# A vision tower layer: half of the attention heads normalised with features on the partitions, by way of DMA

### Which function is being tuned?

```python
logits = jnp.einsum('bhqd,bhkd->bhqk', q, k) / math.sqrt(HEAD_DIM)
attn = jax.nn.softmax(logits, axis=-1)
vals = jnp.einsum('bhqk,bhkd->bhqd', attn, v)
vals = vals.transpose(0, 2, 1, 3).reshape(B, S, EMBED_DIM)
h = jnp.einsum('bse,oe->bso', vals, w_out) + b_out
# then: h = h + retention(layernorm(h)); h = h + ffn(layernorm(h))
```

### What does the change do?

For the first two of the four groups of each batch element, `oT` is no longer transposed. The value matrix now holds values and ones interleaved, so that in `pv_ps` and `oT` value rows stand on even partitions and copies of the sum on odd ones. SyncE's queue moves the 64 value rows of `oT` into one half of `moved` (features on partitions), and one sum row of each head into `dense` (128 partitions x 16); seven steps after the move VectorE takes the reciprocals there. Two further DMAs put them into `rows` and spread each head's row over its 16 feature partitions in `sums`. At step 50 of the batch element VectorE multiplies `moved` by `sums` (NM); the high and low parts of VT0 come from `moved`, with no transposition. The other two groups go the old way, with `vals` half as wide and VT1 alone. The slots of many stages in `AT`, `AT_LAST` and `END`, the list `VALUES_BEHIND` (6, 10 to 2, 6, 10) and the number of matmuls that warm TensorE up a second time (`WARM_AGAIN`, 8 to 4) are changed with it.

```diff
+MOVED = NG // 2
+OVER_LAG, NORMAL, MOVES = 7, 50, [0, 4, 9]
-VALUES_FIRST, VALUES_BEHIND = (), (6, 10)
+VALUES_FIRST, VALUES_BEHIND = (), (2, 6, 10)
-WARM, WARM_AGAIN = 9, 8
+WARM, WARM_AGAIN = 9, 4
...
# stages
-        if step >= GS + NR_LAG and (step - NR_LAG) % GS == 0 and (step - NR_LAG) // GS - 1 < B * NG:
-            out.append((t, "NR", (step - NR_LAG) // GS - 1, WHOLE))
+        n = (step - NR_LAG) // GS - 1
+        if (step - NR_LAG) % GS == 0 and 0 <= n < B * NG and n % NG >= MOVED:
+            out.append((t, "NR", n, WHOLE))
+        if it >= 0 and t == NORMAL:
+            out.append((t, "NM", it, WHOLE))
...
# SyncE
+                for late, kind in enumerate(MOVES):
+                    n = (step - kind - PV_LAG) // GS
+                    if not 0 <= n < B * NG or (step - kind - PV_LAG) % GS != GS - 1 or n % NG >= MOVED:
+                        continue
+                    b, g = n // NG, n % NG
+                    if late == 0:
+                        sp.wait_ge(o_ready, n + 1)
+                        if b:
+                            sp.wait_ge(s_rows, 16 * (MOVED * (b - 1) + g + 1))
+                            sp.wait_ge(v_low, b)
+                        sp.dma_start(dense[:, g, :], oT[1:P:32, :]).then_inc(s_dense, 16)
+                        sp.dma_start(moved[P // 2 * g:P // 2 * (g + 1), :], oT[0:P:2, :]).then_inc(v_moved, 16)
+                    elif late == 1:
+                        sp.wait_ge(s_over, MOVED * b + g + 1)
+                        if b:
+                            sp.wait_ge(s_spread, 16 * b)
+                        sp.dma_start(rows[HG * g:HG * (g + 1), :], dense[:, g, :]).then_inc(s_rows, 16)
+                    elif g == MOVED - 1:
+                        sp.wait_ge(s_rows, 16 * MOVED * (b + 1))
+                        if b:
+                            sp.wait_ge(v_normal, b)
+                        sp.dma_start(sums[:, :], repeat(rows[:, :].rearrange("p (a s) -> p a s", a=1), 1, HD)).then_inc(s_spread, 16)
...
# TensorE
-                if name in ("VT0", "HT0", "HU0"):
+                if name in ("HT0", "HU0"):
...
+                elif name == "VT1":
+                    if begin:
+                        wait_drained(pe, ("NR", NG * b + NG - 1))
+                    for q in range(QT):
+                        if mine(q, QT):
+                            last = nc.tensor.transpose(o[:, q * P:(q + 1) * P], vals[:, q, :], ident)
...
# ScalarE
-                    if n:
+                    if n and (n - 1) % NG < MOVED:
+                        moves = MOVED * ((n - 1) // NG) + (n - 1) % NG + 1
+                        act.wait_ge(s_dense, 16 * moves)
+                        act.wait_ge(v_moved, 16 * moves)
+                    elif n:
                         wait_full(act, ("NR", n - 1))
                     nc.scalar.copy(oT[:, :], pv_ps[:, :]).then_inc(o_ready, 1)
...
# VectorE
-                    vlink(nc.vector.reciprocal(rsum[:, :, :], o[:, :, :, HD]))
+                    vlink(nc.vector.reciprocal(rsum[:, :, :], o[:, :, :, 1]))
...
+                elif name == "NM":
+                    dve.wait_ge(v_moved, 16 * MOVED * (b + 1))
+                    dve.wait_ge(s_spread, 16 * (b + 1))
+                    nc.vector.tensor_tensor(moved[:, :], moved[:, :], sums[:, :], ALU.mult).then_inc(v_normal, 1)
...
+                    if name == "VT0":
+                        nc.vector.tensor_tensor(low[:, ft, :], moved[:, :], high[:, ft, :], ALU.subtract).then_inc(v_low, 1)
+                        return
...
+                n = (step - OVER_LAG - PV_LAG) // GS
+                if 0 <= n < B * NG and (step - OVER_LAG - PV_LAG) % GS == GS - 1 and n % NG < MOVED:
+                    moves, g = MOVED * (n // NG) + n % NG + 1, n % NG
+                    dve.wait_ge(s_dense, 16 * moves)
+                    nc.vector.reciprocal(dense[:, g, :], dense[:, g, :]).then_inc(s_over, 1)
...
# GpSimd
-                        nc.gpsimd.tensor_tensor(vaug[:, :, heads, 0:HD],
+                        nc.gpsimd.tensor_tensor(vaug[:, :, heads, 0:2 * HD:2],
```

### Where does the old version spend its time?

One profiled execution on the slowest core, in us unless ns is written; L12 is line 12 of the kernel. 1 busy time (PEld: TensorE's weight loads), 2 busy tenths in 40 slices (PEclk: granted clock), 3 DMA queues, 4 the chain that ended last, 5 costly groups with the idle time before them and its releaser, 6 DMA issues. The chain is left out here.

```text
span 448.5 us, 7619 instructions
## 1 busy us (share of the span) xinstructions
PE 416.7 (93%) x2783; PEld 225.6 (50%) x2783; DVE 323.6 (72%) x688; ACT 251.2 (56%) x440; POOL 85.9 (19%) x89
## 2 busy tenths in 40 slices
PE   8999999999999998999999898998999888997597
PEld 3562233246665463345665464334666424584473
DVE  6798787887579892877569893789578842656662
ACT  6467677776553658575653658574344686421141
POOL 4580036034320040033330030011000020100120
PEclk9999999999999999999999999999999999999699
DMA  6717031050000400160000500140000000000011
GB/s 216 201 47 289 1 97 48 27 163 1 2 0 16 129 3 0 49 187 2 1 1 3 140 2 1 46 130 15 1 0 4 1 1 1 0 1 1 2 48 49
DMA packets 18525, 21.63 MB, mean 48 GB/s; under 512 B 2860, under 2 KB 17336, under 8 KB 18232
## 3 DMA queue, kind: packets, MB, share of 16 engines
q1 hardware_dynamic: 18488, 21.13, 16.0%
HBM read 6.31 MB, written 2.10 MB: 19 GB/s over the span
## 5 line engine op out<-in xcount | busy, mean ns | idle before, releaser
L968 ACT ACTIVATE probs<-st_ps 128x512 f32<-128x512 f32 x256 | 146.1, 598 | 105.2 <-PE st_ps L505 103.9
L1276 DVE TENSOR_REDUCE negmax<-mx_ps 128x1 f32<-128x512 f32 x256 | 165.7, 682 | 52.8 <-PE mx_ps L505 52.0
L505 PE MATMUL mx_ps<-kr,qr 96*128 96x512 bf16 x256 | 98.3, 386 | 6.1 <-DVE negmax L1276 4.2
L505 PE MATMUL st_ps<-qr,kr 98*128 98x512 bf16 x256 | 96.9, 381 | 1.8 <-ACT probs L968 1.4
L505 PE MATMUL pv_ps<-probs,vaug 128*32 128x512 f32 x512 | 71.1, 604 | 0.0
L505 PEld LDWEIGHTS mx_ps<-kr,qr 96*128 96x128 bf16 x256 | 25.3, 99 | 89.9 <-DVE negmax L1276 63.7
L505 PEld LDWEIGHTS st_ps<-qr,kr 98*128 98x128 bf16 x256 | 24.8, 98 | 16.4 <-ACT probs L968 9.7
L1361 POOL TENSOR_TENSOR grs<-gvar,mhalf 128x2 f32<-128x2 f32 x4 | 2.8, 691 | 113.1 <-DVE gvar L1172 113.1
L1330 POOL TENSOR_TENSOR vaug<-vstage,fpack 128x512 f32<-128x512 f32 x8 | 10.2, 1279 | 72.1 <-PE pv_ps L505 72.1
L1304 POOL TENSOR_TENSOR rstd<-rstd,mhalf 128x2 f32<-128x2 f32 x16 | 11.4, 711 | 57.7 <-DVE rstd L1020 57.7
L505 PEld LDWEIGHTS pv_ps<-probs,vaug 128*32 128x32 f32 x512 | 12.8, 108 | 18.0 <-issue 15.2
(11 more groups left out here) (306 smaller groups left out, 719.8 us busy)
## 6 DMA issues: line engine op xcount, KB each, us to landing
qr<-split SPq DMA_DIRECT2D x48, 128.0 KB, 2.4
kr<-split SPq DMA_DIRECT2D x48, 128.0 KB, 2.4
hid<-weights SPq DMA_DIRECT2D x1, 1920.0 KB, 9.8
hn<-xt SPq DMA_DIRECT2D x3, 512.0 KB, 3.6
out_dram<-hn SPq DMA_DIRECT2D x6, 256.0 KB
rpack<-rest SPq DMA_DIRECT2D x1, 1223.0 KB, 5.6
hid<-front_weights SPq DMA_DIRECT2D x3, 256.0 KB, 4.2
h<-xt SPq DMA_DIRECT2D x1, 512.0 KB, 5.2
```

What stands on the lines that cost most here:

```text
L505: return nc.tensor.matmul(o, a, b, start=start, stop=stop, skip_group_check=check)
L968: nc.scalar.activation(probs[:, kt % 2, j, :], st_ps[:, step % 2, :], ACT.Exp).then_inc(exp_done, 1)
L1276: nc.vector.tensor_reduce(negmax[:, n % 2, m % GS:m % GS + 1], mx_ps[:, m % 2, :], AX, ALU.max, negate=True).then_inc(max_done, 1)
```

### What were the times without the change?

| | before |
|---|---|
| time, median of 3 runs (lowest to highest) | 450.86 us (450.44 to 451.55) |
| the profiled execution: its time; its span | 450.27 us; 448.5 us |
| TensorE matmuls busy | 416.7 us (93%) |
| VectorE busy | 323.6 us (72%) |
| ScalarE busy | 251.2 us (56%) |
| GpSimd busy | 85.9 us (19%) |
| longest waits of TensorE's weight loads, 60 to 378 us: for VectorE's `negmax` | 47.7 us in 75 waits |
| `oT` copies (one for each group of 16 steps) | 16, first at 48.9, last at 375.6 us |

### What was expected?

TensorE was taken to set the pace (busy 303.67 of 318.00 us), VectorE next. Of 5.3 us saved by removing 48 transposes, 3.7 us was taken, giving about 447.1 us; 8 in 10 between 443.5 and 451.0 us.

### Did it help?

The kernel now needs 0.63% less time.

The changed kernel takes 449.14 us (median of 8 runs, 447.12 to 450.54) beside 451.81 us for the kernel before in the runs beside it: ratio 0.9937, 95% interval 0.9915 to 0.996, so 2.8 us faster (0.0063 x 451.8). The execution that was profiled is the slowest of the eight, 450.54 us with a span of 448.7 us, hardly different from the 448.5 us of before; where it lost and won has to be read by stage.

A forecast was written before the change was run, and what follows sets the result against it.

The forecast's parts named there:

- The gain where TensorE paces: Mostly in the attention loop: 48 transposes at 0.11 us leave TensorE, 5.3 us, of which 3.7 us was taken as gain.
- the moved slots: Other stages' new places: together with four fewer warm-up products, worth less than a microsecond.
- The room for the DMA work: Between DMA issue and the waiting VectorE instruction: seven steps of about 1.3 us, 9 us; a like transfer lands in 2.4 us.
- the strongest way to the other side: VectorE stands at twelve new DMA waits, 0.8 us each: 9.6 us against 3.7 gained, about 456.8 us; slower by over 0.3%: 0.12.
- TensorE's clock: Between 60 and 378 us, where the change acts: full granted clock, with no loss to the clock in the sum.
- 0.5 us less: VectorE net: loses reciprocal and product pairs, 5.4 us; gets eight reciprocals, 2.1 us, and four products, 2.8 us.
- The VT0 subtraction: On VectorE: stays with another source, no change of time counted; the 128x512 subtraction there takes 0.7 us.

### Why the prediction held, and where its steps missed

The forecast was 447.1 us, 3.7 us faster, with a range of 443.5 to 451.0 us; the kernel took 449.14 us, 2.8 us faster by the ratio. Direction and range held. The main cause of the gain is the one forecast, 12 transposes of each batch element off TensorE, but only together with the new places (slots) of the other stages: with the transposes replaced by the DMA way and the slots as before the kernel took 451.48 us, 1.0011 of the time before, and with the new slots and all transposes kept 451.53 us, 1.0006. Three terms were mis-sized, and they partly cancel: the gain behind the first batch element was larger than taken, and a wait for a DMA and a lower clock, both put at nothing in the sum, took the difference back. That the total came so near is in part luck.

In what follows the profiled span is cut at `oT` copies that stand at the same place of the loop in every kernel: the opening, the first, second and third batch element, and the rest.

**The gain where TensorE paces.** The prediction priced the 48 transposes at 0.11 us each, 5.3 us, and took 3.7 of it; it held the moved slots to be worth less than a microsecond together with the shorter warm-up. From the second batch element on, where 40 of the 48 transposes stood (4.4 us at that price), the changed kernel is 5.74 us shorter (1.43 + 1.37 + 2.94). Neither part does that alone. With the DMA way in the old slots these stretches were 3.38 us shorter, with the new slots and all transposes 0.40 us; with nine of the twelve transposes left out of the kernel before, and nothing added, 1.84 of 3.3 us came back. The slots alone are indeed worth under a microsecond; the step that failed is pricing them apart from the transposes. Once these are gone, the new slots are worth 2.4 us there (5.74 - 3.38), 2.0 us more than without. With the nine left out, part of TensorE's freed time became idle time, as the prediction expected of some: in the second batch element 0.69 us less busy made the stretch 0.32 us shorter. Which of the moved slots pay, no run separates.

**The room for the DMA work.** Two DMAs behind the move of the values bring the reciprocals of the sums to their places; the second one spreads 8 rows over 128 partitions, and a product on VectorE (NM) waits for it. The prediction said that a like transfer lands in 2.4 us and that seven steps are 9 us, so VectorE would not wait; it named VectorE's stand at its twelve new waits as the strongest way to the other side, at 0.8 us each. The eight reciprocals never waited, and the move of the values landed in 2.6 us where 2.4 were taken. But both sizes failed for the spread. It took 7.15 us from issue to the product (78.09 to 85.24 us); and 9 us for seven steps goes by the mean step of the whole loop, while in the first batch element, with little other work between the steps, VectorE came to the product 4.8 us after the issue (in the second it came 12.4 us after, and did not wait). It stood 2.36 us. Putting that one product eight steps later, in the first batch element alone, made this stretch 2.27 us shorter and the kernel 445.94 us (ratio 0.9888 instead of 0.9937). This stand is the part of the loss that is shown. The longest stand, 3.40 us in the last batch element, cost nothing that the runs show: it begins at 366.36 us, behind the last maximum (done at 359.35 us), so TensorE has none left to wait for. With all products put later, and 0.5 us left of the 5.8 us of waits, the rest became no shorter (148.92 us for 148.42; the later products made each middle batch element 0.44 us longer, so a gain of that size could hide there). So neither "it has room" nor "0.8 us at each of twelve" was right: two stands in twelve, and one of them cost time.

The Trainium skill, DMA: Bandwidth & Descriptors, "Why a DMA increments its semaphore by 16 and not by 1", says that a DMA uses the largest number of engines up to 16 that divides the outermost dimension (of a size above one) on both of its sides. Here that is the 8 partitions of `rows`, so by that rule eight engines carry the spread. The trace agrees as far as it goes: the mean busy share of the 16 engines is 0.43 during the spread and 0.76 during the copies of the keys (rows in the last section).

**TensorE's clock.** The prediction counted the clock as full, as it was in the loop of before. The clock of the changed kernel, profiled once, falls in the first batch element too. The stages view of after, microsecond by microsecond:

```profile
58.00:59.00 1.00, 0.72 (x4) 0.11 (x2) 0.59 (x2) 0.24 (x1) 0.38 (x1) 1.00 0.09 8
59.00:60.00 1.00, 0.53 (x2) 0.11 (x2) 0.97 (x4) 0.35 (x1) 0.00 (x0) 1.00 0.00 0
60.00:61.00 1.00, 1.00 (x7) 0.63 (x6) 1.00 (x2) 0.89 (x2) 0.00 (x0) 1.00 0.06 16
61.00:62.00 1.00, 1.00 (x7) 0.14 (x6) 1.00 (x4) 0.81 (x2) 0.71 (x1) 0.69 0.03 4
62.00:63.00 1.00, 1.00 (x9) 0.18 (x8) 0.38 (x1) 0.60 (x1) 0.56 (x1) 0.50 0.02 4
```

The clock column goes from 1.00 to 0.50 (2.4 to 1.2 GHz) at about 61.4 us, behind two microseconds in which TensorE was busy for 0.72 and 0.53. Such a microsecond alone does not decide it: the kernel before was busy for 0.50 between 57 and 58 us, and its clock stayed at 1.00. All six profiled kernels with fewer transposes have a mean clock of 0.96 in the first batch element, the two with all of them 1.00; in five of the six it falls near 60 us, with the DMA way in the old slots at about 85 us, behind the stand at the product. The kernel before with nine of twelve transposes left out shows what that is worth:

```profile
49.15:94.57 45.42, 44.05 (x233) 13.80 (x232) 35.60 (x69) 32.32 (x58) 11.27 (x9) 0.96 0.20 54
```

It is 1.31 us longer there than the kernel before (44.11 us), with less work and no wait of a new kind. Whole executions leave it open how often the fall comes. Of the eight of the changed kernel two had a mean clock of 0.992 (447.12 and 449.52 us), three 0.989 (447.82 to 448.77 us) and three 0.985 (450.25 to 450.54 us). Of 37 of the kernel before, in two sets, 27 had 0.992 and one 0.985; but of twelve with all transposes and the new slots four were below 0.992 too (0.985 to 0.988), and the profiled execution with nine transposes left out shows the fall at a mean of 0.992. So the mean of an execution does not tell whether the clock fell in the first batch element, and with one profile of each kernel it is not shown that the missing transposes bring the fall; no run put other work in their place.

**VectorE.** The forecast was 0.5 us less; the page shows 0.5 us more (323.6 to 324.1). The product NM took 0.69 us and a reciprocal 0.24 us, as priced. The VT0 subtraction, held to stay as it was, took 1.12 us at two of its four places instead of 0.68: its operands now both lie in SBUF. The timeline of after, GpSimd and VectorE at the second and third of the four:

```profile
201.71 2.53 POOL L1403 TENSOR_TENSOR x_low<-hn,x_high 128x512 fp32r<-128x512 f32 x2 [0.69 <-ACT x_high L957]
203.68 1.12 DVE L1145 TENSOR_TENSOR z_low<-moved,z_high 128x512 fp32r<-128x512 f32 x1 [0.74 <-ACT z_high L950]
303.73 0.69 DVE L1145 TENSOR_TENSOR z_low<-moved,z_high 128x512 fp32r<-128x512 f32 x1
```

It is long beside a GpSimd subtraction that runs to 204.24 us (201.71 + 2.53), and 0.69 us with none. The Trainium skill, SBUF — State Buffer, "SBUF: two separate sides", says that a VectorE instruction with two SBUF inputs and a GpSimd instruction that reads SBUF exclude each other while one of them runs; the two long cases agree. What it costs the kernel, no run separates.

The profiled execution of the changed kernel adds up: 5.74 us gained from the second batch element on, 2.53 us lost in the opening and 3.41 us in the first batch element, 0.2 us longer in all. It is the slowest of the eight, and its opening lost time to the low clock, which two of the four profiled kernels with the shorter warm-up show; so its losses are not those of the median, 2.8 us faster. Of them only the stand is measured by itself, 2.27 us; what the clock takes from the median is open.

### What carries over to other kernels?

A wait placed by counting steps must be checked where the steps are shortest, and with the duration of that very transfer: here the spread of 8 partitions over 128 took 7.15 us from issue to use, where copies of half its size landed in 2.4 us. Work taken off the engine that sets the pace brought 3.4 us here, from the second batch element on, in the old places of the other work and 5.7 us in new ones, and the new places alone 0.4 us; so the two are tried together, and apart only to learn. Of several stands of an engine, ask of each who waits behind it, and move each by itself: here one of 2.4 us, with maxima behind it, cost 2.3 us, and one of 3.4 us, with none, nothing that shows.

### What was not expected of the hardware?

The spread from 8 to 128 partitions moved 256 KB at 49 GB/s where copies of 128 KB with 2.4 us to landing reach 204 GB/s; the stages view of after during each (the last two columns are the DMA share and GB/s):

```profile
79.00:84.00 5.00, 4.87 (x29) 1.21 (x28) 3.12 (x6) 3.54 (x8) 1.35 (x2) 1.00 0.43 49
...
69.43:72.60 3.17, 3.17 (x20) 0.89 (x17) 1.99 (x4) 2.46 (x6) 2.88 (x3) 1.00 0.76 204
```

The busy share of the engines accounts for less than a factor of two of the four in the rate. The rest lies in the packets: in the first stretch 112 packets of 2 KB took 0.30 us each (41.5% of 16 engines in 5.00 us), in the second 711 of 0.9 KB on average 0.054 us each (76.2% in 3.17 us), so a byte took about 2.4 times as long; why is open. And a kernel with less work for TensorE got a lower clock in the one execution profiled: with nine of twelve transposes left out and nothing added, the first batch element took 1.31 us more.
